# Graph block on one core: the order of the prologue's key-value turns, and the router's two halves in one matmul

### Which function is being tuned?

```python
xn = layernorm(x)
# graph convolution: degrees from dst, then gather, scale, sum by target
deg = segment_sum(ones, dst_with_loops, N);  dinv = rsqrt(deg)
h = xn @ W.T;  gcn = segment_sum(h[src] * dinv[src] * dinv[dst], dst, N) + b
# linear attention, 8 heads of 32: k and v normalised per head
kv = einsum('hnd,hne->hde', ln(k), ln(v)) / N        # sum over ALL nodes
mix = gelu((q @ kv + xn) @ w1 + b1) @ w2 + b2 + xn
x = x + a * xn + (1 - a) * gcn + mix
# experts: softmax router (256 -> 8), three layers of 256x256 each
x = x + sum_e softmax(ln(x) @ Wr + br)[e] * expert_e(ln(x))
```

### What does the change do?

ScalarE copies the counts first and then the bias rows. The transposes, high parts and low parts of the first four tiles are made before and among the table's pairs (`EARLY = 4`), with the weights' high and low parts, so that TensorE can project three tiles while the table is written. The check of the edge order moves from ahead of the loop into turns 6 and 10. The turns at which the units, their one-hot matrices and their evacuations stand are later in the loop. In the router the weights' high and low halves lie side by side, so one matmul with 16 columns replaces two with 8, and VectorE adds the two halves of the logits. The logits now lie where the transposes' bank part begins.

```diff
-UNIT_TURNS = {3: (0, 0), 7: (0, 1), 10: (1, 0), 14: (1, 1), 17: (2, 0), 20: (2, 1), 24: (3, 0), 27: (3, 1)}
-HOT_TURNS = {1: (0, 0), 2: (0, 1), 5: (1, 0), 9: (1, 1), 12: (2, 0), 16: (2, 1), 19: (3, 0), 22: (3, 1), 26: (4, 0)}
-EVAC_TURNS = {9: 0, 16: 1, 22: 2, 29: 3}
-CHECK_TURN = 16
+UNIT_TURNS = {7: (0, 0), 10: (0, 1), 13: (1, 0), 16: (1, 1), 18: (2, 0), 21: (2, 1), 24: (3, 0), 27: (3, 1)}
+HOT_TURNS = {3: (0, 0), 5: (0, 1), 8: (1, 0), 11: (1, 1), 14: (2, 0), 17: (2, 1), 19: (3, 0), 22: (3, 1), 25: (4, 0)}
+EVAC_TURNS = {12: 0, 17: 1, 22: 2, 29: 3}
+EARLY = 4
+ORDER_TURN, FLAG_TURN = 6, 10
+CHECK_TURN = 17
...
 # ScalarE
-            act.wait_ge(S["bn_v"], 1)
-            act.activation(T["bntmp"][:, :, :, :], T["bntmp"][:, :, :, :], ACT.Sqrt).then_inc(S["bn_sd"], 1)
+            act.wait_ge(S["cnt_ps"], 1)
+            act.activation(T["cnt_ab"]..., CNT..., ACT.Copy).then_inc(S["cnt_sb"], 1)
+            act.wait_ge(S["consts"], CONSTS)
+            act.activation(onesr[:, :], T["one33"][:, :], ACT.Copy).then_inc(S["wrest_hi"], 1)
+            kv_high(0)
+            kv_high(1)
+            act.wait_ge(S["wkv_ready"], 1)
+            act.activation(wkv[:, 0, :, :], wsm[:, :, O_KV:O_KV + 512], ACT.Copy).then_inc(S["wrest_hi"], 1)
...
             act.wait_ge(S["bo_in"], 16 * TG)
             for r in (0, 32):
                 act.activation(bo4[r:r + 32, :, :], bo_f[:, :, :], ACT.Copy).then_inc(S["bo_hi"], 1)
-
-            act.wait_ge(S["cnt_ps"], 1)
-            act.activation(T["cnt_ab"]..., CNT..., ACT.Copy).then_inc(S["cnt_sb"], 1)
...
             act.activation(T["deg"][:, :], T["deg"][:, :], ACT.Sqrt).then_inc(S["deg_sqrt"], 1)
+            kv_high(2)
...
             for pair in range(NT // 2):
                 table_high(pair)
+                if pair == 2:
+                    kv_high(3)
...
 # VectorE
+            kv_low(0)
+            kv_low(1)
+            dve.wait_ge(S["wrest_hi"], 2)
+            dve.tensor_tensor(wkv[:, 1, :, :], wsm[:, :, O_KV:O_KV + 512], wkv[:, 0, :, :].bitcast(f32), ALU.subtract)\
+                .then_inc(S["wrest_lo"], 1)
+
             dve.wait_ge(S["cnt_in"], 16)
...
+            dve.wait_ge(S["wrest_hi"], 4)
+            dve.tensor_tensor(bkvs[32:33, :], T["bkv"][32:33, :], T["sq"][32:33, :], ALU.subtract)\
+                .then_inc(S["wrest_lo"], 1)
+            kv_low(2)
             for pair in range(NT // 2):
                 table_low(pair)
+                if pair == 2:
+                    kv_low(3)
...
             for t in range(NT + 3):
                 if 2 <= t < NT + 2:
                     kv_squares(t - 2)
-                if t < NT:
+                if EARLY <= t < NT:
                     kv_low(t)
                 if t >= 3:
                     v_add(t - 3)
+                if t == ORDER_TURN:
+                    check_order()
+                if t == FLAG_TURN:
+                    set_flag()
...
             def softmax(q):
                 dve.wait_ge(S["r_ps"], q + 1)
-                dve.tensor_tensor(lg[:, :, :], ML.rearrange("p (t e) -> p t e", t=TG), bc_out(br_b[:, :], TG), ALU.add)\
-                    .then_inc(S["r_lg"], 1)
+                parts = ML.rearrange("p (t h e) -> p t h e", t=TG, h=2)
+                dve.tensor_tensor(lg[:, :, :], parts[:, :, 0, :], bc_out(br_b[:, :], TG), ALU.add)\
+                    .then_inc(S["r_sum1"], 1)
+                dve.wait_ge(S["r_sum1"], q + 1)
+                dve.tensor_tensor(lg[:, :, :], parts[:, :, 1, :], lg[:, :, :], ALU.add).then_inc(S["r_lg"], 1)
...
 # TensorE
+            for t in range(EARLY):
+                kv_transpose(t)
             pe.wait_ge(S["cnt_in"], 16)
...
-            kv_transpose(0)
             for t in range(NT + 3):
                 if 1 <= t <= NT:
                     kv_project(t - 1)
-                if t + 1 < NT:
+                if EARLY <= t + 1 < NT:
                     kv_transpose(t + 1)
+                if t == FLAG_TURN - 1:
+                    order_sum()
...
                 for t in range(TG):
                     w = slice(t * P, t * P + P)
-                    out = ML[:, EXP * t:EXP * t + EXP]
+                    at = 2 * EXP * t
                     for k in range(2):
-                        pe.matmul(out, x2T[:, 0, k, w], wrs[:, 0, k, :], start=k == 0, stop=False)
-                        pe.matmul(out, x2T[:, 0, k, w], wrs[:, 1, k, :], start=False, stop=False)
-                        ins = pe.matmul(out, x2T[:, 1, k, w], wrs[:, 0, k, :], start=False, stop=k == 1)
+                        pe.matmul(ML[:, at:at + 2 * EXP], x2T[:, 0, k, w], wrs_t[:, k, :, :].rearrange("p h e -> p (h e)"),
+                                  start=k == 0, stop=k == 1, skip_group_check=True)
+                        ins = pe.matmul(ML[:, at:at + EXP], x2T[:, 1, k, w], wrs_t[:, k, 0, :], start=False,
+                                        stop=k == 1, skip_group_check=True)
```

More of the change, by code:

```diff
@@ L56 @@
 M_ST, M_BC, M_FL = 0, 64, 100
-BASE_TURN, WREST_TURN, OWN_TURN = 17, 8, 28
+BASE_TURN, WREST_TURN, OWN_TURN = 18, 8, 28
 def build(nc, x_d, edges_d, wffn_d, bn_d, wsm_d, col_d, row_d, bo_d, out_d):
@@ L91, in build @@
         wms = sb("wms", [128, 2, 2, D], f32r)
-        wrs = sb("wrs", [128, 2, 2, EXP], f32r)
+        wrs_t = sb("wrs", [128, 2, 2, EXP], f32r)
+        wrs = wrs_t[:, :, :, :].rearrange("p c h e -> p h c e")
         bnsc = sb("bnsc", [128, 2, EXP, 2], f32)
@@ L221, in build @@
         MT = B[7][:, D:D + 2 * P]
-        ML = B[7][:P, D + 2 * P:D + 2 * P + TG * EXP]
+        ML = B[7][:P, D:D + 2 * TG * EXP]
         S = {n: sem(n) for n in (
@@ L242, in build @@
             "mt_ps mt_hi mt_lo mp_ps mp_free st_ready var_ready std_ready rs_ready nmr_ready xn2_ready "
-            "g_ps g_act g_hi g_lo r_ps r_lg r_max r_sub r_exp r_sum w_ready xg_in bs_in0 bs_in1 bs_in2 bs_in3 pa_ps pa_free row_added bs_used "
+            "g_ps g_act g_hi g_lo r_ps r_sum1 r_lg r_max r_sub r_exp r_sum w_ready xg_in bs_in0 bs_in1 bs_in2 bs_in3 pa_ps pa_free row_added bs_used "
             "l1_ps l1_act l1_hi l1_lo l2_ps l2_act l2_hi l2_lo y_ps y_used out_sent"
@@ L556, in _, with kv_high @@
                 normalize(i)
-            act.wait_ge(S["bn_v"], 1)
-            act.activation(T["bntmp"][:, :, :, :], T["bntmp"][:, :, :, :], ACT.Sqrt).then_inc(S["bn_sd"], 1)
+            def kv_high(t):
+                act.wait_ge(S["tr_ps"], t + 1)
+                after(act, "kv_ps", t - (XT - 1))
+                after(act, f"xT_out{t % XT}", t // XT * 16)
+                act.activation(xT[:, t % XT, 0, :, :], TRP[t % 2][:, 0:2 * P].rearrange("p (c n) -> p c n", c=2), ACT.Copy)\
+                    .then_inc(S["xT_hi"], 1)
+            act.wait_ge(S["cnt_ps"], 1)
+            act.activation(T["cnt_ab"][:, :].rearrange("p (h b) -> p b h", h=2),
+                           CNT[:2 * CA, 0:2 * CB].rearrange("p (b h) -> p b h", h=2), ACT.Copy).then_inc(S["cnt_sb"], 1)
+            act.wait_ge(S["consts"], CONSTS)
[4 more added lines that the diff above has]
+            act.activation(wkv[:, 0, :, :], wsm[:, :, O_KV:O_KV + 512], ACT.Copy).then_inc(S["wrest_hi"], 1)
+            act.wait_ge(S["wkv_ready"], 2)
+            act.activation(T["sq"][0:33, :].bitcast(f32r), T["bkv"][:, :], ACT.Copy).then_inc(S["wrest_hi"], 1)
+            act.activation(bkvs[0:32, :], T["bkv"][0:32, :], ACT.Copy).then_inc(S["wrest_hi"], 1)
             act.wait_ge(S["bo_in"], 16 * TG)
@@ L562, in _ @@
                 act.activation(bo4[r:r + 32, :, :], bo_f[:, :, :], ACT.Copy).then_inc(S["bo_hi"], 1)
-            act.wait_ge(S["cnt_ps"], 1)
-            act.activation(T["cnt_ab"][:, :].rearrange("p (h b) -> p b h", h=2),
-                           CNT[:2 * CA, 0:2 * CB].rearrange("p (b h) -> p b h", h=2), ACT.Copy).then_inc(S["cnt_sb"], 1)
+            act.wait_ge(S["bn_v"], 1)
+            act.activation(T["bntmp"][:, :, :, :], T["bntmp"][:, :, :, :], ACT.Sqrt).then_inc(S["bn_sd"], 1)
             act.wait_ge(S["deg_sb"], 1)
             act.activation(T["deg"][:, :], T["deg"][:, :], ACT.Sqrt).then_inc(S["deg_sqrt"], 1)
+            kv_high(2)
             def table_high(n):
@@ L882, in _, with kv_low @@
                               ALU.add).then_inc(S["wkv_ready"], 1)
+            def kv_low(t):
+                k = t % XT
+                dve.wait_ge(S["xT_hi"], t + 1)
+                dve.tensor_tensor(xT[:, k, 1, :, :], TRP[k % 2][:, 0:2 * P].rearrange("p (c n) -> p c n", c=2),
+                                  xT[:, k, 0, :, :].bitcast(f32), ALU.subtract).then_inc(S["xT_lo"], 1)
+            kv_low(0)
[3 more added lines that the diff above has]
+                .then_inc(S["wrest_lo"], 1)
             dve.wait_ge(S["cnt_in"], 16)
@@ L913, in table_low @@
                 ins.then_inc(S["tb_ready"], 1)
+            dve.wait_ge(S["wrest_hi"], 4)
+            dve.tensor_tensor(bkvs[32:33, :], T["bkv"][32:33, :], T["sq"][32:33, :], ALU.subtract)\
+                .then_inc(S["wrest_lo"], 1)
+            kv_low(2)
```

(28 more changed lines are left out.)

### What does the profiler show before the change?

One profiled execution on the slowest core, in us unless ns is written; L12 is line 12 of the kernel. 1 busy time (PEld: TensorE's weight loads), 2 busy tenths in 40 slices (PEclk: granted clock), 3 DMA queues, 4 the chain that ended last, 5 costly groups with the idle time before them and its releaser, 6 DMA issues.

```text
span 827.7 us, 13885 instructions
## 1 busy us (share of the span) xinstructions
PE 754.1 (91%) x4490; PEld 689.4 (83%) x4490; DVE 521.8 (63%) x1141; ACT 440.4 (53%) x748; POOL 494.8 (60%) x492
## 2 busy tenths in 40 slices
PE   1844999967899999999999999999999999998995
PEld 1632777756799899999999999999999999987995
DVE  6877787786567665656565655666555656555443
ACT  2965343326656556555555556555655555555552
POOL 4106777775557777777677777777777777300000
PEclk9999999998899999999999999999999999999998
DMA  9927567739423435333433353333533334100000
GB/s 211 350 82 212 177 183 211 231 108 374 135 73 104 119 102 162 111 107 106 149 117 106 106 161 106 109 108 100 162 106 106 106 111 119 51 0 23 2 1 22
DMA packets 53565, 104.12 MB, mean 126 GB/s; under 512 B 13818, under 2 KB 36826, under 8 KB 53335
## 3 DMA queue, kind: packets, MB, share of 16 engines
q0 software_dynamic: 22624, 61.96, 25.7%
q1 hardware_dynamic: 29895, 36.20, 14.0%
q10 hardware_dynamic: 1008, 5.51, 1.7%
HBM read 87.55 MB, written 19.29 MB: 129 GB/s over the span
## 4 chain that ended last, share of the span: by engine, by line
PE 80%; DVE 7%; POOL 4%; issue 3%; DMA 2%; ACT 2%; SPq 1%; ACTq 0%; DVEq 0%; POOLq 0%
PE bank L1420 11%; PE bank L1573 6%; PE bank L1575 6%; PE bank L1574 6%; PE bank L1555 5%; PE bank L1556 5%; PE bank L1541 5%; PE bank L1561 5%; PE bank L1542 5%; PE bank L1543 5%; POOL G L464 3%; PE bank L1398 2%; PE bank L1399 2%; PE bank L1400 2%; DMA p_rowv<-row_in 2%
## 5 line engine op out<-in xcount | busy, mean ns | idle before, releaser
L464 POOL DMA_INDIRECT G<-table_d,win x448 | 472.8, 1055 | 167.7 <-issue 138.3
L671 ACT ACTIVATE t<-bank,bnbi,bnsc 128x448 f32<-128x448 f32 x224 | 156.0, 723 | 140.5 <-PE bank L1561 73.2
L1155 DVE TENSOR_TENSOR h<-t,h 128x896 fp32r<-128x896 f32 x112 | 121.8, 1093 | 163.9 <-ACT h L681 163.3
L681 ACT ACTIVATE h<-t 128x896 fp32r<-128x896 f32 x112 | 105.7, 951 | 69.1 <-PE bank L1575 68.8
L1573 PE MATMUL bank<-whi,h 128*112 128x256 f32 x448 | 129.2, 288 | 3.8 <-DVE acc L1244 3.8
L1574 PE MATMUL bank<-wlo,h 128*112 128x256 f32 x448 | 127.9, 285 | 0.0
L1575 PE MATMUL bank<-whi,h 128*112 128x256 f32 x448 | 127.8, 285 | 0.0
L1420 PE MATMUL bank<-G,oh 128*112 128x512 f16 x448 | 112.9, 396 | 1.1 <-DMA G<-table_d,win 1.1
L1420 PEld LDWEIGHTS bank<-G,oh 128*112 128x112 f16 x448 | 100.0, 283 | 2.2 <-issue 1.2
L1541 PE MATMUL bank<-x2T,whi 128*128 128x448 f32 x224 | 89.1, 398 | 0.9 <-DVE x2T L1171 0.9
L1244 DVE SCALAR_TENSOR_TENSOR acc<-bank,wn,acc 112x256 f32<-112x256 f32 x196 | 81.6, 475 | 7.8 <-PE bank L1575 7.8
(11 more groups left out here) (241 smaller groups left out, 1287.0 us busy)
## 6 DMA issues: line engine op xcount, KB each, us to landing
G<-table_d,win POOLq DMA_INDIRECT x448
xnT_d<-xT SPq DMA_DIRECT2D x28, 224.0 KB, 2.6
xg<-xnT_d SPq DMA_DIRECT2D x7, 896.0 KB, 5.8
wraw<-wffn_in ACTq DMA_DIRECT2D x7, 768.0 KB, 8.5
x_all<-x_in SPq DMA_DIRECT2D x4, 784.0 KB, 13.4
self_d<-xn SPq DMA_DIRECT2D x4, 784.0 KB, 8.4
xc_d<-x_in SPq DMA_DIRECT2D x1, 3136.0 KB, 19.6
bs<-xc_d SPq DMA_DIRECT2D x28, 112.0 KB, 2.1
```

The costliest lines, as they stand in the source:

```text
L464: pool.indirect_dma_start(G[:, u, s, :], None, table_d, bass.IndirectOffsetOnAxis(ap=win[:, t, u * US + s, 0:1], axis=0),).then_inc(S[f"ga ...
L671: act.activation(buf[:, c, :], banks[c][:, 0:GN], ACT.Relu, bias=bnbi[:, l, e, c:c + 1], scale=bnsc[:, l, e, c:c + 1]).then_inc(S[name + " ...
```

### How long did it take before?

| | us |
|---|---|
| median of 3 | 825.76 |
| lowest, highest | 825.55, 835.62 |
| profiled execution, its own time | 829.42 |
| its span | 827.7 |

### What was expected?

GpSimd's gathers were to limit the prologue's gain and TensorE to set the router's pace: 825.8 - 5.0 (prologue) - 5.5 (router) + 0.2 (added addition), about 815.5 us, range 809.5 to 821.5.

### Faster or slower?

The edit saved 0.77% of the run time.

| | median us | lowest, highest | runs |
|---|---|---|---|
| before | 832.0 | 825.55, 838.97 | 20 |
| with the change | 825.62 | 821.68, 827.68 | 20 |

The ratio is 0.9923, with a 95% interval of 0.9901 to 0.9945: 0.8% faster, where the forecast from 825.76 us (815.5) was 1.2%. The first three times of before gave a median of 825.76 us; over 20 it is 832.0 us, so the base that the forecast was made from was low. The profiled executions took 829.42 us (span 827.7) before and 827.31 us (span 825.6) after.

A forecast was written before the change was run, and what follows sets the result against it.

The forecast's parts named there:

- The router: Expert stage: 16 instead of 24 small matmuls at 0.10 us save 0.8 us a group, 5.5 us in seven groups.
- The prologue's 5 us: Key-value turns before the experts: unit 7 ready 6 us sooner, about 1 us given back at the unit after the loop.
- the start of the gathers: Prologue, GpSimd: counts copied 2.1 us earlier, less pieces among VectorE's table subtractions, start the gathers some 1.3 us earlier.
- The smaller term: Prologue: counts copied ahead of the two bias copies go at about 49.7 instead of 51.80 us, 2.1 us earlier.
- The gathers' landing: End of the key-value turns: unit 7 has its data about 3 us after its last gather starts, near 158.5 us.
- The rival in the prediction: Prologue turns: VectorE falls behind, units and order check wait, gathers eat the router's gain; 828 us, no separate chance given.

### Why was the prediction half right?

**The router was right.** It was to save 8 of 24 small matmuls at 0.10 us in each of seven groups, 5.5 us, because TensorE sets the pace there and the gathers can follow. With the router changed alone the kernel took 0.9933 (0.9908 to 0.9959) of the time before, 5.6 us, and the stretch from the first to the last layer-1 matmul of the experts went from 601.8 to 594.8 us. It is the main cause of the measured 0.8% (ratio 0.9923).

**The prologue's 5 us failed.** With the prologue's part alone the kernel took 0.9977 (0.9946 to 1.0008) of the time before, which can't be told from nothing. The step that failed is the start of the gathers, with which the table's rows are fetched. The forecast took it to be 1.3 us earlier: 2.1 us from the edge counts, which are copied sooner, less about 0.9 us for pieces inserted among the table's subtractions, and the table's landing as before. So it put what the change's own new stores cost that landing at nothing, without a reason. The gathers started 4.2 us later, at 79.53 instead of 75.33 us. Of that, 0.8 us is the execution's own: the nodes were loaded that much later, ahead of all that the change touches. Two terms were wrong.

The larger is a cost that the sum didn't have. Projecting three tiles early also makes four tiles ready to be stored, 224 KB each, and SyncE issues them between 62 and 73 us, while the table's own stores already keep the transfer engines 87 to 94% busy (64 to 72 us, before). GpSimd's wait for the landing of the table went from 3.35 to 7.01 us. With those four stores held back until the table had landed, the wait was 3.49 us, the gathers started at 75.01 us, the first expert matmul came at 197.4 us instead of 205.7, and the kernel took 818.91 us instead of 825.62, a ratio of 0.9854 to the kernel before. With the router changed alone it took 824.8 us. So without the early stores the prologue's part is worth some 5.9 us where 5 was forecast (3.7 to 4.1 us in the profiles, with the drift of the first loads taken out), and the stores took most of it. The Trainium skill, DMA: Bandwidth & Descriptors, section Queues, rings and completion order, says that each transfer engine goes round the queue rows that have work, a packet at a time. By that rule two streams issued by two engines share it. The trace agrees: the table is issued by GpSimd and the tiles by SyncE, and the median landing of the table's last seven stores went from 3.9 to 5.9 us.

The smaller term was the counts. The copy was early by 1.8 us, but its transfer was issued right behind a 784 KB store and took 3.22 us instead of 1.81. With the counts' round trip through HBM put ahead of that store, the transfer took 1.81 us again, the table began 1.4 us earlier counted from the first use of the loaded nodes, and the kernel took 823.72 us instead of 825.62, hardly clear of the noise.

**The gathers' landing was taken too short.** A unit is half a tile's gathers, eight of them. The forecast had unit 7, the last in the key-value turns, ready 3 us after its last gather starts, near 158.5 us instead of 164.49 before. It came at 167.64 us: 5.5 us of the miss are the gathers' start, and 3.9 us are that TensorE took the unit 6.9 us after its last gather had started, without a wait for it. TensorE had been held up two units earlier. Unit 5's last gather starts at 139.93 us and TensorE gets the unit at 146.69, 6.8 us later, while 1.8 MB of loads issued from 131 to 136 us land. The kernel before took unit 5 at 142.45 us with no wait, 6.7 us after its last gather had started, so its turns ran late enough to hide such a landing. With the loads issued three turns earlier the wait only moved to the unit before (4.72 us), and the time was 826.36 us.

**A wait can cost more than its length.** After 4.62 us of idle time TensorE ran the next unit in 3.77 us instead of 2.0. The granted clock is 0.50 (1.2 GHz) from 92 to 96 us and 1.00 (2.4 GHz) from 100 us on. It isn't so each time, and the length of the wait alone doesn't tell: after 3.35 us (router alone) and 3.26 us (prologue alone) a unit took 2.09 us, and after 2.65 and 2.50 us, with the counts' round trip put first, 3.53 and 3.39 us. This is a part of why removing a delay of about 4 us gave 6.7; how much was not measured by itself.

**The rival in the prediction hardly came.** VectorE was to fall behind with three turns owed, and the time was to be 828 us. TensorE waited for it 2.7 us at the end of the turns, as before, and once more: with three tiles projected it waited 2.73 us until 73.57 us, so that the fourth was begun at 74.73 us and not near 72, still ahead of the gathers. No unit and no sum of the order check waited for VectorE.

**The base was low.** The forecast was made from 825.76 us, the median of three times; over 20 executions the kernel before takes 832.0. So a part of the 10.1 us by which 815.5 us missed is the base. A ratio of 0.9876 was forecast, outside the measured interval (0.9901 to 0.9945) too, so the miss is not the base alone. Another base of the forecast was one execution's as well: the three turns that were moved took 3.9 us each in the profile of before, but 3.7, 2.2 and 2.1 us with the router changed alone, where the same code reached the faster matmuls at 77.8 and not at 88.5 us.

### What carries over to other kernels?

When work is moved forward into a stretch, list what its results trigger at once, stores above all, and look at how busy the transfer engines are there: a transfer that all wait for is lengthened by stores that nobody waits for (GpSimd's wait went from 3.35 to 7.01 us here), and one wait on the issuing engine can give that back. Before marks of two profiles are subtracted, look at a mark ahead of the change: here it moved by up to 3 us between executions, with the landing of the first loads. Count a lead on one engine only up to the next producer that paces it, here GpSimd's gathers at 10.1 us a unit. A saving of small matmuls in a stretch that TensorE bounds can be counted at their spacing and comes out in full.

### What did the runs show of the hardware?

Stores of 224 KB landed in 3.7 and 3.9 us (medians of seven) while the transfer engines moved 256 to 289 GB/s for one stream, from 64 to 72 us before. With a second stream beside it the medians were 4.5 and 5.9 us for the first and 7.0 us for the second, at much the same total rate (267 to 298 GB/s from 64 to 76 us). So the total hardly grew; the landing of each did.

With a stationary operand of 128x112 in fp32 the router's matmuls follow one another at 0.10 us with 8 columns and with 16: the second half of the router's weights came free.

After the change the projections' matmuls of 512 columns follow at 0.43 us under the table, at a granted clock of 0.50 (1.2 GHz). In the profile of before they have the same 0.43 us from 77 to 80 us at a granted clock that reads 1.00, and 0.23 us from 91 us on. So the granted clock alone didn't tell the speed there, and the spacing did.
